# Weight quantization interleaved with the sequence stage; transposes evicted by ScalarE from two banks

## The diff under test

The 48 weight jobs, with their load, quantization and transposes, move from their own loop after the values into the loop over the sequence chunks: one step after each chunk, two after each even one. All transposes are evicted by ScalarE and not VectorE, and alternate between two PSUM banks (psE and psC, later psE and psD); the wait for an eviction is placed before the next write to that bank and once at the end of the call. The evictions of the values and of the attention output also move to ScalarE. The stage functions of a job are the same as before but for the eviction; they are moved as they stand.

```diff
-            for j0 in range(0, nchunk, 4):
+        _evmark = {}
+
+        def transpose8(src_tile_fn, dst0_ap_fn, nchunk, evac_eng="scalar", bank=None,
+                       banks=None):
+            bks = banks if banks is not None else [bank if bank is not None else psE]
+            sem = "VE" if evac_eng == "vector" else "AE"
+            for gi, j0 in enumerate(range(0, nchunk, 4)):
+                bk = bks[gi % len(bks)]
+                mk = _evmark.get(id(bk))
+                if mk is not None:
+                    S.wait_at("tensor", mk[0], mk[1])
                 jn = min(4, nchunk - j0)
                 for j in range(j0, j0 + jn):
-                    S.op("tensor", lambda E, s=src_tile_fn(j), d=pe_bank[:, 128 * (j - j0):128 * (j - j0) + 128]:
+                    S.op("tensor", lambda E, s=src_tile_fn(j), d=bk[:, 128 * (j - j0):128 * (j - j0) + 128]:
                          E.matmul(d, s, ident[:, :], start=True, stop=True),
                          inc="PE" if j == j0 + jn - 1 else None)
                 w(evac_eng, "PE")
-                ps3 = pe_bank[:, 0:128 * jn].rearrange("p (j c) -> p j c", c=128)
+                ps3 = bk[:, 0:128 * jn].rearrange("p (j c) -> p j c", c=128)
                 dst3 = dst0_ap_fn(j0, jn)
                 if evac_eng == "vector":
                     S.op("vector", lambda E, s=ps3, d=dst3: E.tensor_copy(out=d, in_=s), inc="VE")
                 else:
                     S.op("scalar", lambda E, s=ps3, d=dst3: E.activation(
                         out=d, in_=s, func=ACT.Identity), inc="AE")
-                S.wait(("tensor"), "VE" if evac_eng == "vector" else "AE")
+                _evmark[id(bk)] = (sem, S.c(sem))
+            S.wait(("tensor"), sem)
 
...
+        def stage_Q(i):
+            par, nb = i % 2, job_nb(i)
+            buf = wstr0 if par == 0 else wstr1
+            o = 64 * par
+            v3 = buf.ap()[:, 0:32 * nb].rearrange("p (b e) -> p b e", e=32)
+            q3 = wqnat.ap()[:, 2048 * par:2048 * par + 32 * nb].rearrange("p (b e) -> p b e", e=32)
+            ebb = qa_eb.ap()[:, o:o + nb].unsqueeze(2).broadcast_to([128, nb, 32])
+            S.wait_at("vector", "PE", S.c("PE"))
+            S.op("vector", lambda E, a=v3, b=ebb: E.tensor_tensor(
+                out=a, in0=a, in1=b, op=ALU.subtract), inc="VE")
+            S.wait_at("vector", "VE", S.c("VE"))
+            S.op("vector", lambda E, a=v3, b=ebb, q=q3: E.tensor_tensor(
+                out=q, in0=a, in1=b, op=ALU.add), inc="VE")
+            S.wait_at("tensor", "VE", S.c("VE"))
+
+        def stage_T(i):
+            kind, n = jobs[i]
+            par = i % 2
+            base = 2048 * par
+            if kind == "fc":
+                transpose8(lambda j, b=base: wqnat[:, b + 128 * j:b + 128 * j + 128],
+                           lambda j0, jn, h_=n: wfcTq.ap().rearrange(
+                               "p (j r) -> p j r", r=HID)[:, j0:j0 + jn,
+                                                          128 * h_:128 * h_ + 128],
+                           8, evac_eng="scalar", banks=[psE, psC])
+            else:
+                h_, hf = n // 2, n % 2
+                transpose8(lambda j, b=base: wqnat[:, b + 128 * j:b + 128 * j + 128],
+                           lambda j0, jn, hh=h_, f_=hf: wpjTq.ap().rearrange(
+                               "p (j r) -> p j r", r=D)[:, 16 * f_ + j0:16 * f_ + j0 + jn,
+                                                        128 * hh:128 * hh + 128],
+                           16, evac_eng="scalar", banks=[psE, psC])
+
+        NJOB = len(jobs)
+        wf_totals[0] = job_dma(0)
+        wf_totals[1] = job_dma(1)
+        _wstate = {"i": 0}
+
+        def w_step():
+            i = _wstate["i"]
+            if i > NJOB:
+                return False
+            _wstate["i"] = i + 1
+            if i < NJOB:
+                stage_R(i)
+                stage_L(i)
+            if i >= 1:
+                stage_Q(i - 1)
+                if i + 1 < NJOB:
+                    S.wait_at("sync", "VE", S.c("VE"))
+                    wf_totals[i + 1] = job_dma(i + 1)
+            if i < NJOB:
+                stage_E1(i)
+                stage_X(i)
+            if i >= 1:
+                S.wait_at("tensor", "VE", S.c("VE"))
+                stage_T(i - 1)
+            if i < NJOB:
+                stage_S(i)
+            return True
 
...
                     S.wait_at("gpsimd", "PE", S.c("PE"))
                     sems_ch[ch + 1] = xs_dma(ch + 1)
+            w_step()
+            if ch % 2 == 0:
+                w_step()
+        while w_step():
+            pass
 
...
-        for i in range(NJOB + 1):
-            if i < NJOB:
-                stage_R(i)
-                stage_L(i)
-            if i >= 1:
-                stage_Q(i - 1)
-                if i + 1 < NJOB:
-                    S.wait_at("sync", "VE", S.c("VE"))
-                    wf_totals[i + 1] = job_dma(i + 1)
-            if i < NJOB:
-                stage_E1(i)
-                stage_X(i)
-            if i >= 1:
-                stage_T(i - 1)
-            if i < NJOB:
-                stage_S(i)
+        w("scalar", "PE")
+        S.op("scalar", lambda E: E.activation(out=vcm[:, 0:512], in_=psB[:, 0:512],
+                                              func=ACT.Identity), inc="AE")
...
             transpose8(lambda j, o=eb: ebuf[:, o + 128 * j:o + 128 * j + 128],
                        lambda j0, jn, o=eb: ebuf.ap()[:, o:o + 2048].rearrange(
                            "p (j c) -> p j c", c=128)[:, j0:j0 + jn, :],
-                       16, evac_eng="vector")
+                       16, evac_eng="scalar", banks=[psE, psD])
             for m0 in range(0, 8, 4):
                 for mm in range(4):
                     m = m0 + mm
@@ -767,13 +793,14 @@
                         psD[64:128, c:c + 128], vcm[:, 64 * h:64 * h + 64],
                         ebuf[:, o + 128 * g:o + 128 * g + 128], start=True, stop=True,
                         tile_position=(0, 64)), inc="PE" if mm == 3 else None)
-                S.wait_at("vector", "PE", S.c("PE"))
+                S.wait_at("scalar", "PE", S.c("PE"))
                 dst3 = ofm.ap().rearrange("p (m q) -> p m q", q=512)[
                     :, m0:m0 + 4, 128 * u:128 * u + 128]
                 ps3 = psD.ap().rearrange("p (m c) -> p m c", c=128)
-                S.op("vector", lambda E, d=dst3, s_=ps3: E.tensor_copy(
-                    out=d, in_=s_), inc="VE")
-                S.wait_at("tensor", "VE", S.c("VE"))
+                S.op("scalar", lambda E, d=dst3, s_=ps3: E.activation(
+                    out=d, in_=s_, func=ACT.Identity), inc="AE")
+                S.wait_at("tensor", "AE", S.c("AE"))
+                _evmark[id(psD)] = ("AE", S.c("AE"))
 
...
             transpose8(lambda j: xqb[:, 128 * j:128 * j + 128],
                        lambda j0, jn, xp=xpar: xqfm.ap().rearrange(
                            "p (j c) -> p j c", c=128)[:, 8 * xp + j0:8 * xp + j0 + jn, :],
-                       8, evac_eng="vector", bank=psD)
+                       8, evac_eng="scalar", banks=[psE, psD])
 
         def p2_fc1(t, g):
             xpar = t % 2
@@ -957,7 +986,7 @@
                 transpose8(lambda j: hqb[:, 128 * j:128 * j + 128],
                            lambda j0, jn, s_=gs: hqT.ap().rearrange(
                                "p (j c) -> p j c", c=128)[:, 8 * s_ + j0:8 * s_ + j0 + jn, :],
-                           8, evac_eng="vector")
+                           8, evac_eng="scalar", banks=[psE, psD])
                 for half in range(2):
                     cl = half * 512
                     for cj in range(8):
```

More of the change, by code:

```diff
@@ L302, in xs_stats @@
[L302 to L341, removed]
-                S.wait_at("vector", "PE", S.c("PE"))
[L343 to L350, removed]
-                S.wait_at("tensor", "VE", S.c("VE"))
[L352 to L400, removed]
-                psC[:, 0:128], psC[:, 512:640], psD[:, 0:128], psE[:, 0:128]]
-        wk_v = wk_in.rearrange("(k p) f -> p k f", p=128)
-        for hf in range(2):
-            S.wait_at("gpsimd", "PE", S.c("PE"))
-            S.op("gpsimd", lambda E, h=hf: E.dma_start(
-                out=wbuf.ap().rearrange("p (k f) -> p k f", f=D),
-                in_=wk_v[:, 4 * h:4 * h + 4, :]), inc="WBF", amt=16)
-            S.wait_at("tensor", "WBF", S.c("WBF"))
-            for m in range(8):
-                for kl in range(4):
-                    k = 4 * hf + kl
-                    S.op("tensor", lambda E, m_=m, k_=k, kk=kl: E.matmul(
-                        kdst[m_],
-                        wbuf[:, kk * D + m_ * 128: kk * D + m_ * 128 + 128],
-                        summ_fm[:, k_ * 128:k_ * 128 + 128],
-                        start=(k_ == 0), stop=(k_ == 7)),
-                        inc="PE" if (m == 7 and kl == 3) else None)
@@ L418, in build_nc @@
-        w("scalar", "PE")
-        for m in range(8):
```

(194 more changed lines are left out.)

25 lines of the change are left out of this document (3 added, 22 removed).

## The computation

```python
def block_quant(v, m_bits, bk):              # m_bits 3, bk 32
    vb = v.reshape(*lead, K // bk, bk)
    amax = jnp.max(jnp.abs(vb), axis=-1, keepdims=True)
    e = jnp.floor(jnp.log2(jnp.maximum(amax, tiny)))
    scale = jnp.exp2(e - m_bits)
    q = jnp.round(vb / scale) * scale
...
# attention: summary = mean of each window of 64 tokens of layernorm(x)
q = (x @ Wq + bq)
k = (summary @ Wk + bk)
v = (summary @ Wv + bv)
scores = where(ends <= positions, q k^T / sqrt(64), -inf)   # 16 heads
out = softmax(scores) @ v @ Wo + bo
...
x = x + attention(layernorm(x))
h = block_quant(layernorm(x)) @ block_quant(w_fc).T + b_fc   # 1024 -> 4096
h = gelu(h)
x = x + block_quant(h) @ block_quant(w_proj).T + b_proj      # 4096 -> 1024
```

## Baseline

| | |
|---|---|
| time, median of 3 runs | 3182.0 us (3180.9 to 3186.2) |
| the profiled execution: time, span | 3188.0 us, 3186.4 us |
| span of the cores | 3168.4 to 3186.4 us |
| TensorE matmul busy | 1041.0 us (33%) |
| VectorE busy | 1351.3 us (42%) |
| ScalarE busy | 289.9 us (9%) |
| chain that ended last | DVE 36%, PE 31%, issue 13%, DMA 12%, ACT 6% |

### One profiled run, no edit

How to read it: one execution, slowest core, us unless ns; L and a number is a source line. 1 busy time by engine, 2 the same in 40 slices (tenths; PEclk the granted TensorE clock), 3 DMA queues, 4 the chain that set the end, 5 groups by cost and what they waited for, 6 DMA issues and landing times.

```text
span 3186.4 us, 17444 instructions; the slowest of 8 cores (3168.4 to 3186.4 us)
## 1 busy us (share of the span) xinstructions
PE 1041.0 (33%) x5012; PEld 455.5 (14%) x5088; DVE 1351.3 (42%) x2601; ACT 289.9 (9%) x514; POOL 40.0 (1%) x60
## 2 busy tenths in 40 slices
PE   1111111111111223332233424444444445444445
PEld 0000001000000111110111101122222222221112
DVE  3233224777777342132421344444444443444443
ACT  0000000000000010100101001111111111111111
POOL 0000000000000000000000000000000000000000
PEclk9999995555555556655566567777777777777777
DMA  3222222111221202203022010000000000000000
GB/s 60 39 34 40 39 39 61 60 59 53 79 66 66 50 16 66 40 14 79 14 66 40 14 40 13 14 14 13 14 14 14 13 14 14 14 13 10 4 13 13
DMA packets 38398, 106.56 MB, mean 33 GB/s; under 512 B 5520, under 2 KB 5536, under 8 KB 36256
## 3 DMA queue, kind: packets, MB, share of 16 engines
q0 software_dynamic: 19392, 37.77, 7.2%
q1 hardware_dynamic: 18912, 67.68, 6.4%
HBM read 126.42 MB, written 16.78 MB: 45 GB/s over the span
## 4 chain that ended last, share of the span: by engine, by line
DVE 36%; PE 31%; issue 13%; DMA 12%; ACT 6%; DVEq 1%; SPq 0%; ACTq 0%; POOL 0%; POOLq 0%
PE psC L965 9%; DMA xsq<-xseq 5%; PE psE L234 5%; DVE hqT L240 3%; DVE wstr L558 2%; DVE qa_amax L480 2%; DVE qa_amax L943 2%; DMA wbuf<-wq_in 2%; PE psA L913 2%; PE psB L913 2%; PE psA L909 2%; PE psB L909 2%; DVE ebuf L240 1%; DVE bnscr L308 1%; DVEq L1008 1%
## 5 line engine op out<-in xcount | busy, mean ns | idle before, releaser
L965 PE MATMUL psC<-wpjTq,hqT 128*128 128x512 bf16 x992 | 282.6, 442 | 67.2 <-DVE hqT L240 65.1
L234 PE MATMUL psE<-ident,wqnat 128*128 128x128 bf16 x512 | 74.8, 300 | 470.2 <-DVE qa_e L499 385.9
L234 PE MATMUL psE<-ident,hqb 128*128 128x128 bf16 x512 | 62.0, 259 | 413.8 <-DVE hqb L224 353.0
L943 DVE TENSOR_REDUCE qa_amax<-hbuf 128x32 f32<-128x1024 f32 x64 | 74.9, 1212 | 219.6 <-ACT hbuf L929 219.6
L240 DVE CAST hqT<-psE 128x512 bf16<-128x512 f32 x128 | 88.5, 691 | 177.2 <-PE psE L234 177.2
L352 PE MATMUL psA<-xsq,patt 128*128 128x512 bf16 x62 | 36.3, 585 | 358.0 <-DVE meanb L349 358.0
L308 DVE BATCH_NORM_STATS2 bnscr<-xsq 128x6 f32<-128x512 bf16 x64 | 44.4, 694 | 226.7 <-DMA xsq<-xseq 223.4
L965 PEld LDWEIGHTS psC<-wpjTq,hqT 128*128 128x128 bf16 x1024 | 107.4, 110 | 220.2 <-issue 149.2
L234 PEld LDWEIGHTS psE<-ident,wqnat 128*128 128x128 bf16 x512 | 44.4, 126 | 500.9 <-issue 500.9
L740 DVE TENSOR_TENSOR ebuf<-ebuf,mask_sb 128x2048 bf16<-128x2048 bf16 x16 | 19.6, 1222 | 217.0 <-ACT ebuf L731 217.0
L929 ACT ACT_TABLE_LOAD x32 | 41.1, 1283 | 756.7 <-PE psA L920 756.7
(11 more groups left out here) (216 smaller groups left out, 1854.7 us busy)
## 6 DMA issues: line engine op xcount, KB each, us to landing
xsq<-xseq POOLq DMA_DIRECT2D x32, 512.0 KB, 5.2
wstr<-wfc_in SPq DMA_DIRECT2D x32, 512.0 KB, 3.6
wstr<-wpj_in SPq DMA_DIRECT2D x16, 1024.0 KB, 5.0
xring<-xown SPq DMA_DIRECT2D x16, 512.0 KB, 5.7
wbuf<-wq_in POOLq DMA_DIRECT2D x8, 1024.0 KB, 8.1
wbuf<-wo_in POOLq DMA_DIRECT2D x8, 1024.0 KB, 8.2
xmid_scr<-xmid_t SPq DMA_DIRECT2D x16, 512.0 KB, 2.6
x2r<-xmid_scr SPq DMA_DIRECT2D x16, 512.0 KB, 4.0
```

What stands on the lines that cost most here:

```text
L234: E.matmul(d, s, ident[:, :], start=True, stop=True),
L943: S.op("vector", lambda E, v=hg, o=32 * gi: E.tensor_reduce(out=qa_amax[:, o:o + 32], in_=v, axis=AXX, op=ALU.max, apply_absolute_value=Tr ...
L965: S.op("tensor", lambda E, c_=c, cc=cl, cjj=cj, s_=gs: E.matmul(psC[:, cc:cc + 512], hqT[:, 1024 * s_ + 128 * cjj:1024 * s_ + 128 * cjj + ...
```

## On the chip

New time over old: 0.898, so faster.

The changed kernel takes 2857.0 us (median of 8 runs, 2856.1 to 2859.3) against 3180.7 us before: a ratio of 0.898, with a 95% interval of 0.8971 to 0.899. That is 324 us less.

The account below looks back on a forecast made before the run. The prediction took the kernel up to 1057 us as two serial stages, each bound by one engine chain. Savings of 224 + 38 + 10 + 38 + 14 + 60 = 384 us from 3182 gave 2798 us, range 2740 to 2870.

Parts of the forecast that it names:

- The covered wait: Sequence stage: weight steps of about 9.2 us cover VectorE's whole 7.03 us wait in each of 32 chunks, saving 224 us.
- Contention between the two streams of transfers: First stage, follow-up theory: the missing gain went to contending transfers; without the window wait, time stays within 10 us of 2857.
- The weight steps: Weight stage: cheaper transposes save 38 us in 16 large steps and about 10 us in 32 small ones, 48 us.
- The attention: Attention: ScalarE evictions and two banks save 38 us in softmax transposes and 14 us before the queries, 52 us.
- The transposes before the queries: Attention, ahead of the queries: transposes evicted by ScalarE from two alternating banks save 14 us.
- The feed-forward part: Feed-forward transposes: five pairs in 16 tiles at 0.9 us give 72 us, 60 counted since one pair partly hides.
- The way to end slower: Joined first stage: late transfers and ScalarE's queue cost 7 us per step, overlap lost, about 3200 us; chance of slower 0.02.

## Looking back

### Why the prediction was right, and where it was off

The kernel became 324 us faster for two causes of about the same size: 169 us come from laying the weight steps over the wait for each chunk's transfer, and 160 us from the cheaper transposes, most of it by the second PSUM bank. With the interleaving alone the kernel took 3016.0 us, with the new transposes alone 3025.1 us, with both 2857.0 us, from 3181 to 3185 us before. The forecast was 2798 us in a range of 2740 to 2870 us: right in direction and in both mechanisms, inside the range, but 59 us too low. Luck had a part in that: the first stage gave 73 us less than forecast, and the two later stages 22 us more, without which the time would have been about 2879 us and outside the range.

**The covered wait, forecast 224 us, measured 169 us: the term that was mis-sized.** The prediction took the 7.03 us for which VectorE stood idle before each chunk as one wait for one transfer, since the profile names the transfer as what ended it. The idle time has two parts, as the trace before shows.

```profile
307.96 0.15 DVE L349 CAST meanb<-mv_seq 128x1 bf16<-128x1 f32 x1
...
309.06 0.21 PE L358 MATMUL psD<-meanb,patt 128*128 128x1 bf16 x1
309.83 0.72 POOL L296 DMA_DIRECT2D xsq<-xseq  x1 [13.30 <-PE psD L358]
315.14 0.69 DVE L308 BATCH_NORM_STATS2 bnscr<-xsq 128x6 f32<-128x512 bf16 x1 [7.03 <-DMA xsq<-xseq]
```

VectorE's last operation for a chunk ends at 308.11 us; the window matmuls (they add a chunk to the window sums) run on, the next transfer is issued only at 309.83 us, and the statistics start at 315.14 us. The first part is a wait for TensorE, and the program keeps it ahead of the weight step: 1.34 us before each of 31 reductions, 41.6 us. The rest of the difference is the first chunk (8.7 to 9.1 us, nothing to cover it with) and a few us for the first weight loads. Taking VectorE's wait for the window matmuls out of the changed kernel brought it from 2857.0 to 2822.1 us. Contention between the two streams of transfers, the rival for the missing gain, is refuted: the changed kernel waits 8.7 us in all for chunks, though a transfer lands in 5.6 us in the median instead of 5.2.

The same rows correct the description of the kernel before, by which VectorE works on one chunk while the next one's transfer is under way. The program issues the transfer of a chunk behind the statistics of the chunk before it, and those of the chunk itself are VectorE's next work, so for the 5.31 us from 309.83 to 315.14 us nothing runs beside it. There are three buffers, and the one that the transfer fills is free a whole chunk earlier. A kernel that only issues the transfer earlier is a rival way to the same gain; no run tried it, and so it isn't shown that the interleaving is needed for these 169 us.

**The weight steps, forecast 48 us, measured 30 us.** The 30 us are what the first part lost (1057.1 to 1027.5 us) when only the transposes were changed. A small step takes 9.06 us instead of 9.11, a large one 573.92 - 559.69 = 14.2 us and 587.80 - 573.92 = 13.9 us instead of 15.5. That the small ones gain little was foreseen, for the scale chain (VectorE's small operations that make the scales) waits on ScalarE; the reason was not seen in full. The chain waits for ScalarE's latest count (the number of marked instructions that ScalarE has finished), and that now includes the evictions. So VectorE was relieved of 1.4 us of evictions in a small step and then stood idle for 2.12 us until ScalarE had done them. Over the whole stage VectorE had 551.2 - 464.9 = 86.3 us less to do and lost 68.2 us of waits for transposes, but gained 121.8 us of waits for ScalarE's evictions, which leaves 33 us. A wait for the exponential alone brought the changed kernel to 2773.1 us. Besides, the new code has TensorE wait for the three exponent operations on VectorE before it starts the transposes; in a large step they now start 1.16 us after the first of these begins (567.95 against 566.79 us), where it was 0.23 us (866.04 against 865.81 us). What that wait alone costs wasn't tried.

**The attention, forecast 52 us, measured 69 us.** Four rounds of transposes on two banks take 3.34 us, forecast 3.7: ScalarE starts the second of two evictions 0.49 us after the first, though each takes 0.60 us, and this overlap was not in the sum. The transposes before the queries gained more as well, because ScalarE normalizes the next tile right behind its own evictions: from one normalization to the next a tile takes 3.17 us (877.12 to 880.29) instead of 4.44 us (1072.93 to 1077.37), 16 x 1.27 = 20 us where 14 had been forecast.

**The feed-forward part, forecast 60 us, measured 65 us.** A pair of rounds with the waits of the two engines for each other went from 3.05 us (1905.79 to 1908.84) to 1.91 us (2108.26 to 2110.17), and a later pair, whose first transposes follow other matmuls, from 2.67 us (2242.78 to 2245.45) to 1.71 us (2115.31 to 2117.02): 1.14 and 0.96 us where the forecast has 0.9. Five pairs in 16 tiles would give 91 or 77 us at these sizes, and 65 us came, so 12 to 26 us were hidden, where the forecast allowed 12 us for one pair partly hidden. Which pairs hide it was not read. The good fit of this term rests on two errors that offset each other. One place where time is left shows in VectorE's waits of the changed kernel:

```profile
DVE qa_amax L972 <- ACT xqfm L250: 32.2, 15, 2.5
```

Before it reduces the activations, VectorE waits for ScalarE's latest count, and so for the evictions of the next tile's transposes, which that reduction doesn't need. It is the weight steps' wait once more; a mark wasn't tried here.

**The engine or the bank.** The prediction gave both in one term. With one bank and ScalarE the interleaved kernel takes 3029.8 us, 173 us more than with two banks and ScalarE; with two banks and VectorE for the transposes 2887.8 us, 31 us more. The alternation pays; ScalarE adds that it takes 0.60 us an eviction and starts the next 0.49 us later, where VectorE has 0.69 and 0.61 us. By the Trainium skill, "Perfetto Trace Analysis", section "Matmuls", independent groups of matmuls should rotate through PSUM banks so that the eviction of one overlaps the matmuls of the next. These two runs agree with that rule.

**The way to end slower** (late transfers in both streams and ScalarE's queue in each step, about 3200 us) did not come about. Its second half exists, 121.8 us of waits for ScalarE's evictions, but it took the place of VectorE's own evictions and of the 68.2 us that VectorE had waited for the transposes, rather than adding to them. The 3200 us don't follow from their own terms either: 7 us more in each of 49 steps are 343 us, and 2798 + 343 = 3141 us, or 3365 us without the 224 us of overlap.

### What to carry to other kernels

Before you count an idle time as covered, split it: what had to finish before the transfer was issued stays uncovered unless the filling starts ahead of that wait. Look as well at where the transfer is issued: if its buffer is free earlier, an earlier issue may do without any filling (not tried here). Moving work to an idle engine frees nobody who then waits for that engine's latest count; mark the count of the result that is needed and wait for that. For short transposes with a handshake each way, try a second PSUM bank before another engine: here it was worth 128 us with VectorE's evictions and 173 us with ScalarE's, and the engine 31 us on two banks and nothing on one.

### What the runs showed of the hardware

The mean granted TensorE clock rose from 0.698 to 0.768 on the cores of the two profiles, and a reader may take this for a cause. It is none for the transposes of the weights. Two stretches follow, the weight stage of the kernel before and the joined stage after (the stretch and its length in us, then busy time and count of PE, PEld, DVE, ACT and POOL, then the granted clock, the DMA share and GB/s).

```profile
512.30:1057.10 544.80, 74.83 (x512) 44.41 (x512) 412.51 (x801) 22.87 (x96) 0.00 (x0) 0.50 0.19 60
```

```profile
0.00:802.00 802.00, 132.94 (x712) 67.28 (x713) 464.94 (x1129) 108.34 (x290) 24.20 (x38) 1.00 0.27 64
```

The granted clock was 0.50 (1.2 GHz) in the one and 1.00 (2.4 GHz) in the other, with TensorE idle for most of both. One round of transposes with VectorE's eviction can be compared at the two: 605.89 - 604.36 = 1.53 us in the weight stage before, and in the run with the interleaving alone, at 1.00 from 300 to 325 us, the same:

```profile
311.06 0.59 PE L234 MATMUL psE<-ident,wqnat 128*128 128x128 bf16 x4 [4.31 <-DVE qa_e L332]
311.75 0.69 DVE L240 CAST wfcTq<-psE 128x512 bf16<-128x512 f32 x1
312.59 0.59 PE L234 MATMUL psE<-ident,wqnat 128*128 128x128 bf16 x4 [0.94 <-DVE wfcTq L240]
```

312.59 - 311.06 = 1.53 us, and the eviction starts 0.69 us after the first transpose in both. The 512 transposes of the weights have the same recorded durations in both kernels, 262, 311 and 314 ns (shortest, median, longest). The higher clock bought nothing there; the difference in time is waits. In the two later parts the granted clock moved little, from 0.58 to 0.61 in the attention and from 0.74 to 0.72 in the feed-forward part, where the kernel gained although it fell. What the 0.03 in the attention are worth was not measured.

ScalarE's eviction of 128x512 from PSUM takes 0.60 us and VectorE's 0.69 us, and back to back they start 0.49 and 0.61 us apart. For ScalarE, the Trainium skill, "ScalarE: Activation LUTs", section "What ACT_TABLE_LOAD costs", gives 186 ns + 0.833 ns per element for immediate scale and bias, an estimate of 0.61 us here, and an overlap of about 0.09 us between two in a row. The trace has 0.60 us and an overlap of 0.60 - 0.49 = 0.11 us, and so agrees with both.
